# A hybrid attention and experts layer on 8 cores: one hand-written order of steps for five engines is replaced by another

## The chip, the cores and the metric

The kernel runs on the 8 cores of one Trainium2 chip. Each core takes two of the sixteen sequences and computes the whole layer for them; the cores exchange nothing. The metric is device time in microseconds (us) of the slowest core. Each core has a TensorE (PE) for matmuls and transposes, a VectorE (DVE), a ScalarE (ACT), a GpSimd (POOL) and a SyncE (SP), which here only issues DMAs. Every engine runs its own instruction list strictly in its written order, and waits on semaphores for the others.

## The reference

Sixteen sequences of 256 tokens, 128 channels. First a gated delta rule with 16 heads (key width 64, value width 128), then a mixture of 8 experts (two per token) with a shared expert; all in float32.

```python
q, k, v = x @ w_q, x @ w_k, x @ w_v                 # each then a causal convolution of 4 taps and a silu
beta = sigmoid(x @ w_b) * 2.0
g = -exp(A_log) * softplus(x @ w_a + dt_bias)
q, k = l2norm(q), l2norm(k)
def step(S, inp):                                   # over the 256 tokens
    q_t, k_t, v_t, g_t, b_t = inp
    S = S * exp(g_t)
    mem = einsum('bhk,bhkv->bhv', k_t, S)
    delta = (v_t - mem) * b_t
    S = S + einsum('bhk,bhv->bhkv', k_t, delta)
    return S, einsum('bhk,bhkv->bhv', q_t * scale, S)
y = o * rsqrt(mean(o * o) + eps) * norm_w * silu(x @ w_g)
x = x + y @ w_out                                   # x was layernormed going in
x = x + experts(layernorm(x))                       # softmax router, top 2 of 8, silu(h wg) * (h wu) @ wd, plus a shared one
```

## The kernel before

The 256 tokens of a sequence are cut into two parts of 128, so that a core has four token tiles. The 16 heads are cut into four units of four heads (u = 0 to 3). Within a part the recurrence is replaced by a triangular system: `kk` forms the masked products of keys, the system's matrix is inverted, and the two parts are joined through a state.

The work is cut into named steps, such as `kk.1.0` (unit 1, part 0). Each engine has one function per kind of step, and the table `ORDER` lists, for each of the five engines, the steps in the order in which that engine does them. For TensorE each step also names its PSUM bank or banks: `kk.0.0>52` fills bank 5 for the even heads and bank 2 for the odd ones. A TensorE step first waits until the earlier content of its bank has been read (`claim`). Which semaphore values are waited for follows from the table, so any order without a deadlock computes the same.

The steps that matter below:

- `proj`, `vproj`, `gate`: the projections on TensorE. ScalarE copies two taps of a projection out of PSUM, VectorE adds two more (`conv`, `vconv`, line 971), GpSimd adds the last (`conv_add`, `vconv_add`, line 1292), ScalarE applies silu (lines 760 and 774).
- `decay`: GpSimd makes a matrix (line 1286), TensorE sums it, ScalarE takes the exponential (line 749). `weigh` multiplies it by -beta over the key norm (GpSimd, line 1307). The norm comes from `norms` and `normsT` (TensorE, then VectorE lines 989 to 997). `k_root` takes the square root of a small tile by a power (GpSimd, line 1264, output m_tok), and `vt` on GpSimd multiplies the values by it (line 1315).
- `kk` and `qk` on VectorE multiply the PSUM products by the decays (lines 1005 and 1084).
- `pack` copies the 32x32 diagonal blocks of two units into one tile, in four copies of 32 partitions (line 1022). `gather` transposes it (line 1029). `solve` inverts all these blocks by 30 rounds of a product and a sum (lines 1040 and 1043). `right`, `invert` and `spread` carry the result back (lines 1054, 1065 and 1071). This happens twice: pair 0 stands for units 0 and 1, pair 1 for units 2 and 3.
- `Y32`, `TY`, `WY`, `Y64`, `W64` on TensorE grow the inverses from 32 to 128 rows, each followed by a copy on ScalarE.
- `y`, `state`, `ks`, `qs`, `o`: the solution, the state, and the outputs. `ks` and `qs` are also VectorE steps (line 1108). `squares`, `sums`, `o_root`, `gating`, `turn` and `attn` normalise, gate, transpose and project.
- `hnorm`, `hT`, `logits`, `route`, `up`, `down`: the experts.

VectorE fills its waits inside `solve` with steps of other kinds; the table says where. What one TensorE step must wait for stands in lines such as these:

```python
def claim(*key):
    if key in before:
        await_read(pe, *before[key])
...
def Y32(u):
    claim("Y32", u)
    pe.wait_ge(right_out, 2 * (u // 2 + 1))
```

## Time and profile before

| | |
|---|---|
| median of 3 runs | 303.34 us (302.95 to 305.54) |
| the profiled execution | 302.42 us |
| span of its slowest core, core 4 | 300.6 us |
| spans of the eight cores | 293.3 to 300.6 us |
| busy time on core 4: PE, DVE, ACT, POOL | 260.1, 228.8, 192.4, 124.3 us |

The span runs from a core's first to its last instruction. The profiled execution took 1.8 us more than the span of its slowest core, and is 0.9 us under the median. The profile's page and the rows below are of core 4 unless another core is named. Line 423 is the helper through which nearly every matmul is issued, so TensorE's steps are told apart by their operands.

### The profile page before, as it was taken

The numbers are of one execution on the slowest core, as the hardware profiler recorded it, in microseconds if no ns is written. First come the engines' busy times: TensorE is split into PE (matmuls) and PEld (weight loads), VectorE is DVE, ScalarE is ACT, GpSimd is POOL, SyncE is SP. The second block draws the span as 40 slices with busy tenths as digits, with TensorE's granted clock in tenths as the row PEclk, the third lists the DMA queues.
The fourth block names the chain that finished last, engine by engine and source line by source line (L and its number), as shares of the span: only waits on it lengthen the run. The fifth ranks groups of instructions, "written<-read, shape, count | busy, mean of one in ns | idle before, by whom it ended". The sixth has DMA issues, their size and how long they took to land.

```text
span 300.6 us, 6503 instructions; the slowest of 8 cores (293.3 to 300.6 us)
## 1 busy us (share of the span) xinstructions
PE 260.1 (87%) x2426; PEld 198.7 (66%) x2426; DVE 228.8 (76%) x579; ACT 192.4 (64%) x410; POOL 124.3 (41%) x110
## 2 busy tenths in 40 slices
...
DMA packets 14863, 8.29 MB, mean 28 GB/s; under 512 B 8336, under 2 KB 13808, under 8 KB 14576
## 3 DMA queue, kind: packets, MB, share of 16 engines
...
## 4 chain that ended last, share of the span: by engine, by line
PE 55%; DVE 22%; ACT 11%; issue 7%; POOL 2%; DMA 2%; ACTq 0%; DVEq 0%; POOLq 0%
PE bank L423 49%; DVE solve_prod L1040 4%; DVE state L1043 3%; DVE packed_blocks L1022 3%; PE bank L630 3%; ACT nt L742 2%; ACT qkT L744 2%; DVE eb L1084 2%; PE bank L522 2%; DVE nt L1005 2%; DVE qkT L971 2%; DMA con<-in_consts 2%; ACT nt L762 1%; ACT qkT L760 1%; DVE w_qk L1043 1%
## 5 line engine op out<-in xcount | busy, mean ns | idle before, releaser
L423 PE MATMUL bank<-xT,w_qk 128*128 128x256 f32 (+2 forms) x92 | 35.3, 482 | 4.6 <-DVE qkT L971 2.6
L423 PE MATMUL bank<-xT,w_val 128*128 128x256 f32 (+2 forms) x92 | 33.9, 463 | 1.0 <-DVE qkT L971 0.9
L1315 POOL TENSOR_TENSOR vr<-vr,m_tok 128x512 f32<-128x512 f32 x16 | 17.2, 1088 | 40.4 <-ACT vr L778 40.3
L423 PE MATMUL bank<-qkT 64*128 64x128 f32 x256 | 20.1, 313 | 9.9 <-DVE vT L971 6.9
L423 PEld LDWEIGHTS bank<-xT,w_qk 128*128 128x128 f32 (+1 forms) x92 | 16.9, 197 | 15.8 <-issue 6.4
L423 PEld LDWEIGHTS bank<-qkT 64*128 64x128 f32 x256 | 18.0, 218 | 14.0 <-issue 13.8
L867 ACT ACTIVATE nt<-bank 128x256 f32<-128x256 f32 (+1 forms) x30 | 11.4, 384 | 23.0 <-PE bank L423 22.2
L1264 POOL TENSOR_TENSOR o_fac<-o_z,halves 128x8 f32<-128x8 f32 x8 | 13.2, 1653 | 31.1 <-DVE o_z L1116 31.1
L423 PE MATMUL bank<-gm,con 128*128 128x512 f32 x32 | 18.8, 673 | 7.8 <-ACT sgate L783 2.9
L971 DVE SCALAR_TENSOR_TENSOR vT<-bank,taps_v,vT 128x508 f32<-128x508 f32 (+1 forms) x32 | 23.1, 742 | 2.6 <-ACT vT L768 2.0
L1307 POOL TENSOR_TENSOR eb<-eb,neg_b 128x512 f32<-128x512 f32 x16 | 17.6, 1129 | 18.1 <-DVE neg_b L997 18.1
L1292 POOL TENSOR_TENSOR vT<-vT,vr 128x510 f32<-128x510 f32 x16 | 21.9, 1377 | 7.6 <-DVE vT L971 7.5
L1292 POOL TENSOR_TENSOR qkT<-qkT,nt 128x510 f32<-128x510 f32 x16 | 20.0, 1277 | 8.8 <-DVE qkT L971 8.8
L423 PEld LDWEIGHTS bank<-xT,w_val 128*128 128x128 f32 (+1 forms) x92 | 17.2, 194 | 8.8 <-issue 4.4
L1127 DVE SCALAR_TENSOR_TENSOR vr<-vr,o_fac,sgate 128x128 f32<-128x128 f32 x64 | 21.5, 407 | 1.9 <-POOL o_fac L1264 1.8
L1286 POOL TENSOR_TENSOR gm<-con,g_tok 128x512 f32<-128x512 f32 x16 | 17.4, 1103 | 11.4 <-PE bank L423 9.5
L843 ACT ACTIVATE eb<-vr 128x128 f32<-128x128 f32 x64 | 18.8, 300 | 0.0
L749 ACT ACTIVATE eb<-bank 128x512 f32<-128x512 f32 x16 | 9.1, 604 | 14.5 <-PE bank L423 14.4
L423 PE MATMUL bank<-w_gate,xT 128*128 128x512 f32 x32 | 17.1, 646 | 1.3 <-ACT gamma L736 1.3
L423 PE MATMUL bank<-tinv,nt 32*32 32x32 f32 (+1 forms) x384 | 14.5, 206 | 3.8 <-issue 1.8
L423 PE MATMUL bank<-vr,nt 128*128 128x128 f32 x128 | 17.7, 299 | 0.0
L423 PEld LDWEIGHTS bank<-vr,nt 128*128 128x128 f32 x128 | 17.0, 214 | 0.6 <-issue 0.5
(167 smaller groups left out, 653.9 us busy)
## 6 DMA issues: line engine op xcount, KB each, us to landing
...
```

The lines of the kernel that those rows point to most:

```text
L423: return T.matmul(o, l, r, start=start, stop=stop)
L843: last = A.activation(eb[:, u, g, m, :], vr[:, u % 2, g, m, :], ACT.Square, accum_out=o_ssq[:, u, SEQS * part + seq, h:h + 1])
L867: A.activation(silu_of[0:rows_, m % 4, :], bank("up", h, i, j)[0:rows_, 0:HALF_TOKS], ACT.Silu).then_inc(up_silu, 1)
L971: ins = V.scalar_tensor_tensor(out=dst[:, :, d:], in0=src[:, :, 0:SEQ - d], scalar=t[:, TAPS - 1 - d:TAPS - d], in1=dst[:, :, d:], op0=ALU ...
L1040: ins = V.tensor_tensor(prod, n[:, j, 0:j].unsqueeze(1).broadcast_to([P, cols, j]), n[:, j + 1:, j].unsqueeze(2).broadcast_to([P, cols, j] ...
L1043: ins = V.tensor_tensor(n[:, j + 1:, 0:j], n[:, j + 1:, 0:j], prod, ALU.add)
L1127: last = V.scalar_tensor_tensor(out=v, in0=v, scalar=o_fac[:, u, SEQS * part + seq, h:h + 1], in1=sgate[:, u % 2, g, m, :], op0=ALU.mult, ...
L1264: G.tensor_tensor(out, base, exponents, ALU.pow).then_inc(done, 1)
L1286: G.tensor_tensor(by_pair(gm[:, (n - 1) % 2]), le_mask.unsqueeze(1).unsqueeze(1).broadcast_to([P, SEQS, 2, P]), over_cols(at_unit(g_tok, u ...
L1292: G.tensor_tensor(dst[:, :, 1:], dst[:, :, 1:], src[:, :, 0:SEQ - 1], ALU.add).then_inc(done, 1)
L1307: G.tensor_tensor(e, e, over_cols(at_unit(neg_b, u, g // 2, g % 2), P), ALU.mult).then_inc(weighed, 1)
L1315: G.tensor_tensor(v, v, over_cols(at_unit(m_tok, u, part, par), DV), ALU.mult).then_inc(r_ready, 1)
```

## The change

Only the table `ORDER` differs, on 83 of its lines. The functions, the operations and their shapes are the same; the order of the steps on TensorE, ScalarE, VectorE and GpSimd and the banks of the TensorE steps are new. SyncE's list is unchanged. It has this form throughout:

```diff
@@ -71,96 +71,96 @@
     "tensor": """
-        open>6 ab>2 proj.0.0>4 proj.0.1>2 proj.0.2>1 proj.0.3>4 proj.1.0>7 proj.1.1>6 proj.1.2>0 proj.1.3>4
+        open>3 ab>1 proj.0.0>6 proj.0.1>4 proj.0.2>1 proj.0.3>2 proj.1.0>0 proj.1.1>3 proj.1.2>7 proj.1.3>2
...
     "vector": """
-        log_decays.18 normsT.0 conv.3.1 conv.3.2 conv.3.3 normsT.1 kk.0.0 kk.0.1 qk.0.0 kk.1.0 kk.1.1 pack.0.0
+        vconv.0.2 vconv.0.3 conv.3.1 conv.3.2 normsT.1 conv.3.3 kk.0.0 kk.0.1 kk.1.0 kk.1.1 pack.0.0 pack.0.1
```

Place one is VectorE before the first `solve`. Before:

```order
L971 SCALAR_TENSOR_TENSOR qkT<-bank,taps_q,qkT 128x2x254
L971 SCALAR_TENSOR_TENSOR qkT<-bank,taps_q,qkT 128x2x253
L989 TENSOR_SCALAR z_qk<-bank 128x32
L994 TENSOR_SCALAR z_qk<-z_qk 128x4x4
L995 RECIPROCAL r_k<-z_qk 128x16
L997 SCALAR_TENSOR_TENSOR neg_b<-r_k,beta_tok 128x4x4
L1005 TENSOR_TENSOR nt<-bank,eb 128x512 x4
L1078 TENSOR_SCALAR kscale<-eb 128x4 x2
L1084 SCALAR_TENSOR_TENSOR eb<-bank,eb 128x512 x2
L1005 TENSOR_TENSOR nt<-bank,eb 128x512 x4
L1022 COPY packed_blocks<-nt 32x1024 x4
L1029 STREAM_TRANSPOSE state<-packed_blocks 128x1024
```

And after:

```order
L989 TENSOR_SCALAR z_qk<-bank 128x32
L994 TENSOR_SCALAR z_qk<-z_qk 128x4x4
L995 RECIPROCAL r_k<-z_qk 128x16
L997 SCALAR_TENSOR_TENSOR neg_b<-r_k,beta_tok 128x4x4
L971 SCALAR_TENSOR_TENSOR qkT<-bank,taps_q,qkT 128x2x254
L971 SCALAR_TENSOR_TENSOR qkT<-bank,taps_q,qkT 128x2x253
L1005 TENSOR_TENSOR nt<-bank,eb 128x512 x8
L1022 COPY packed_blocks<-nt 32x1024 x4
L1078 TENSOR_SCALAR kscale<-eb 128x4 x2
L1084 SCALAR_TENSOR_TENSOR eb<-bank,eb 128x512 x2
L1029 STREAM_TRANSPOSE state<-packed_blocks 128x1024
L1084 SCALAR_TENSOR_TENSOR eb<-bank,eb 128x512 x2
```

`normsT.1` (lines 989 to 997) stands ahead of the last convolution `conv.3.3` instead of behind it; `qk.0.0` stands behind `pack.0` instead of between the units' `kk`; and `qk.0.1`, which stood in the middle of the solve, stands ahead of it.

Place two is GpSimd in the same stretch, from `vconv_add.0.3` to `conv_add.3.3`. Before:

```order
L1292 TENSOR_TENSOR vT<-vT,vr 128x2x255
L1264 TENSOR_TENSOR m_tok<-z_qk,halves 128x4x4
L1286 TENSOR_TENSOR gm<-con,g_tok 128x512 x2
L1307 TENSOR_TENSOR eb<-eb,neg_b 128x512 x2
L1292 TENSOR_TENSOR qkT<-qkT,nt 128x2x255 x2
L1286 TENSOR_TENSOR gm<-con,g_tok 128x512
L1307 TENSOR_TENSOR eb<-eb,neg_b 128x512 x6
L1286 TENSOR_TENSOR gm<-con,g_tok 128x512
L1292 TENSOR_TENSOR qkT<-qkT,nt 128x2x255 x2
```

And after:

```order
L1307 TENSOR_TENSOR eb<-eb,neg_b 128x512 x2
L1292 TENSOR_TENSOR qkT<-qkT,nt 128x2x255
L1307 TENSOR_TENSOR eb<-eb,neg_b 128x512
L1292 TENSOR_TENSOR qkT<-qkT,nt 128x2x255
L1307 TENSOR_TENSOR eb<-eb,neg_b 128x512 x3
L1286 TENSOR_TENSOR gm<-con,g_tok 128x512 x3
L1292 TENSOR_TENSOR qkT<-qkT,nt 128x2x255
L1286 TENSOR_TENSOR gm<-con,g_tok 128x512 x2
L1256 TENSOR_SCALAR neg_gamma<-gamma 128x32
L1264 TENSOR_TENSOR m_tok<-z_qk,halves 128x4x4
```

`k_root.0` (line 1264) stands behind the eight `weigh` steps of units 0 and 1 instead of ahead of them. Between `weigh.0.0` and the last of the eight, `decay.1.2` and `decay.1.3` stand early, and from `weigh.0.2` on only the two `conv_add` steps do.

Place three is TensorE between the steps `o.0.0` and `y.1.0`, around `ks.0`. Before (`ks.0` is state,qkT; `Y64` is tinv,nt; `ktok` is line 583; `vt` is line 522; `W64` is nt,y; `y` is vr,nt; `o` is vr,eb):

```order
L423 MATMUL bank<-vr,eb 128x128 x8
L423 MATMUL bank<-qkT 128x128 x16
L423 MATMUL bank<-state,qkT 128x128 x8
L423 MATMUL bank<-tinv,nt 64x64 x8
L583 MATMUL bank<-con,qkT 128x128 x8
L522 MATMUL bank<-con,vT 128x128 x4
L423 MATMUL bank<-nt,y 64x64 x16
L423 MATMUL bank<-tinv,nt 64x64 x8
L423 MATMUL bank<-vr,nt 128x128 x16
```

And after:

```order
L423 MATMUL bank<-vr,eb 128x128 x8
L423 MATMUL bank<-tinv,nt 64x64 x8
L423 MATMUL bank<-qkT 128x128 x8
L423 MATMUL bank<-nt,y 64x64 x8
L522 MATMUL bank<-con,vT 128x128 x8
L423 MATMUL bank<-state,qkT 128x128 x8
L423 MATMUL bank<-nt,y 64x64 x8
L423 MATMUL bank<-tinv,nt 64x64 x8
L583 MATMUL bank<-con,qkT 128x128 x4
L423 MATMUL bank<-vr,nt 128x128 x16
```

`Y64.1.0` stood behind `ks.0`, and is now ahead of it with `qk.3.0`, one `W64` and two `vt`. Up to `y.0.1` the list holds the same steps before and after, and so it does up to `Y32.2` and up to `hT.0`.

## Rows read from the trace of the kernel before

**Rows 1.** The cores: span, and mean granted clock of TensorE.

```profile
core 4: 300.6 us, clock 0.934
core 5: 294.5 us, clock 0.952
core 6: 297.1 us, clock 0.925
```

**Rows 2.** Busy time by stretch, core 4 (us; PE, PEld, DVE, ACT, POOL; PE's clock).

```profile
140.00:176.00 36.00, 35.90 (x340) 31.43 (x339) 29.37 (x86) 22.39 (x63) 6.47 (x6) 0.86 0.01 1
176.00:250.00 74.00, 72.17 (x893) 62.78 (x887) 49.00 (x130) 56.70 (x159) 36.82 (x27) 0.98 0.16 40
```

**Rows 3.** TensorE in order of time, core 4: start, length, [idle before, releaser].

```profile
139.72 1.14 PE L423 MATMUL bank<-tinv,nt 64*64 64x64 f32 x16 [1.27 <-DVE eb L1084]
...
147.64 5.89 PE L423 MATMUL bank<-vr,nt 128*128 128x128 f32 x32
```

**Rows 4.** Core 5: the same stretch by windows (columns of rows 2), and by time.

```profile
140.00:154.00 14.00, 14.00 (x167) 13.13 (x165) 12.59 (x39) 8.22 (x14) 2.99 (x3) 1.00 0.01 3
...
144.31 3.84 PE L423 MATMUL bank<-vr,nt 128*128 128x128 f32 x32
```

**Rows 5.** VectorE before the first solve, core 4.

```profile
54.82 3.08 DVE L994 TENSOR_SCALAR z_qk<-z_qk 128x16 f32<-128x16 f32 x1
...
60.58 0.91 DVE L1078 TENSOR_SCALAR kscale<-eb 128x4 f32<-128x4 f32 x2
61.57 1.29 DVE L1084 SCALAR_TENSOR_TENSOR eb<-bank,eb 128x512 f32<-128x512 f32 x2
63.20 2.48 DVE L1005 TENSOR_TENSOR nt<-bank,eb 128x512 f32<-128x512 f32 x4 [0.34 <-PE bank L423]
65.72 4.30 DVE L1022 COPY packed_blocks<-nt 32x1024 f32<-32x1024 f32 x4
70.06 1.99 DVE L1029 STREAM_TRANSPOSE state<-packed_blocks 128x1024 f32<-128x1024 f32 x1
```

**Rows 6.** GpSimd in the same stretch.

```profile
45.48 2.92 POOL L1264 TENSOR_TENSOR m_tok<-z_qk,halves 128x16 f32<-128x16 f32 x1
...
55.82 2.04 POOL L1307 TENSOR_TENSOR eb<-eb,neg_b 128x512 f32<-128x512 f32 x2
58.34 4.05 POOL L1307 TENSOR_TENSOR eb<-eb,neg_b 128x512 f32<-128x512 f32 x4 [0.47 <-DVE neg_b L997]
```

**Rows 7.** VectorE where GpSimd is idle (L994), and up to the second gather.

```profile
93.88 0.17 DVE L994 TENSOR_SCALAR z_qk<-z_qk 128x16 f32<-128x16 f32 x1
...
117.96 5.86 DVE L1022 COPY packed_blocks<-nt 32x1024 f32<-32x1024 f32 x4
123.85 1.97 DVE L1029 STREAM_TRANSPOSE w_qk<-packed_blocks 128x1024 f32<-128x1024 f32 x1
```

**Rows 8.** GpSimd beside the second pack.

```profile
116.99 6.27 POOL L1292 TENSOR_TENSOR vT<-vT,vr 128x510 f32<-128x510 f32 x4
```

**Rows 9.** VectorE in the second solve, core 4: `ks.0`.

```profile
142.65 2.15 DVE L1108 SCALAR_TENSOR_TENSOR vr<-bank,neg_gamma,vr 128x128 f32<-128x128 f32 x8
```

**Rows 10.** VectorE on core 5, end of the second solve: `right.1.1`.

```profile
169.16 0.68 DVE L1059 COPY tinv<-tinv 32x1024 f32<-32x1024 f32 x1
```

**Rows 11.** TensorE on core 5: `Y32.2` and `Y32.3`, then `turn.1.1`.

```profile
169.99 2.21 PE L423 MATMUL bank<-tinv,nt 32*32 32x32 f32 x128
...
198.41 0.63 PE L630 MATMUL bank<-con,vr 128*128 128x128 f32 x4 [1.22 <-DVE vr L1127]
```

**Rows 12.** GpSimd on core 5: `k_root.2` and `k_root.3`, right ahead of `o_root.1.1`.

```profile
186.14 6.22 POOL L1264 TENSOR_TENSOR m_tok<-z_qk,halves 128x16 f32<-128x16 f32 x2
```

**Rows 13.** ScalarE: a load of its function table, and its longest idle time.

```profile
56.88 1.28 ACT L774 ACT_TABLE_LOAD   x1
58.17 1.06 ACT L774 ACTIVATE vT<-vT 128x1024 f32<-128x1024 f32 x1
...
102.24 0.60 ACT L749 ACTIVATE eb<-bank 128x512 f32<-128x512 f32 x1 [10.81 <-PE bank L423]
```

More of the change, by code:

```diff
@@ new lines @@
+        vt.0.2>1 vproj.1.0>0 vproj.1.1>2 vt.0.3>4 norms.2>3 norms.3>4 vproj.1.2>5 normsT.2>4 gate.0.0>3 normsT.3>7
+        gate.0.1>4 decay.3.1>1 decay.3.2>4 kk.2.0>52 kk.2.1>34 vproj.1.3>1 decay.3.3>0 kk.3.0>75 kk.3.1>20 Y32.0>4
+        ktok.0>6 gate.0.2>7 TY.0>4 WY.0>5 gate.0.3>1 gate.1.0>6 gate.1.1>5 Y32.1>0 Y64.0.0>2 qk.1.0>75 qk.1.1>03
+        W64.0.0>4 WY.1>1 y.0.0>42 qk.2.0>61 qk.2.1>40 state.0>3 TY.1>2 ktok.1>7 Y64.0.1>5 o.0.0>61 Y64.1.0>4
+        qk.3.0>26 W64.0.1>7 vt.1.0>1 vt.1.1>5 ks.0>20 W64.1.0>3 Y64.1.1>4 ktok.2>5 y.0.1>60 y.1.0>27 vt.1.2>2
@@ L121 @@
[L121 to L124 removed]
+        log_decays.7 log_decays.8 log_decays.9 log_decays.10 log_decays.11 conv.0.0 conv.0.1 conv.0.2 conv.0.3
```

156 lines of the change are left out of this document (75 added, 81 removed).

## The prediction, made before the changed kernel ran

> **What bounds the kernel now.** I read the cores first. Core 4 is the slowest at 300.6 us; core 6 comes next at 297.1, and core 5 is a usual one at 294.5 [rows 1]. So the time is made by one core, and I must know what sets it apart. The order of time on TensorE shows it: core 4 begins the 32 matmuls of `y.0.1` and `y.1.0` at 147.64 and they take 5.89 us; core 5 begins them at 144.31 and needs 3.84 [rows 3, 4]. That is 3.33 us behind at their start and 2.05 us more while they run, 5.4 us in all. The granted clock of core 4 from 140 to 176 us is 0.86 of full speed [rows 2], which is a mixture of its two levels, 1.2 and 2.4 GHz. Ahead of the stretch at the lower level, TensorE stood idle for 1.27 us before `Y64.1.0`, because VectorE had not yet read the bank of `qk.2.1` [rows 3]. On core 5 the clock was 1.00 from 140 to 154 us, that is 2.4 GHz [rows 4]. What the clock costs is therefore those 5.4 us, on one core.
>
> Next come the stretches. From 140 to 176 us TensorE is busy for 35.90 of 36 us, and from 176 to 250 for 72.17 of 74 [rows 2]. From about 140 us on nothing but TensorE's list sets the end, and since each of its lists up to `y.0.1`, up to `Y32.2` and up to `hT.0` holds the same steps before and after, the change can win there only by arriving earlier, or by removing a wait. Before 140 us the chain of waits runs through VectorE: `kk.1.1` ends at 65.68, `pack.0` runs from 65.72 for 4.30, `gather.0` ends at 72.05 [rows 5], then comes the first solve, and `pack.1` from 117.96 for 5.86 and `gather.1`, which ends at 125.82 [rows 7]. The two chains meet again at `Y32.2`: on core 5 VectorE ends `right.1.1` at 169.84, and TensorE starts `Y32.2` at 169.99 [rows 10, 11]. Both must come earlier for a gain.
>
> **The change, part by part.** First the stretch before the first solve. In `normsT.1` a VectorE instruction on 16 elements takes 3.08 us, where the same one takes 0.17 with GpSimd idle [rows 5, 7]. In those 3.08 us GpSimd did three operations of 1.04 without a pause; the last two are in [rows 6]. In the new order GpSimd's next work after `conv_add.3.1` is `weigh.1.0`, which itself waits for `normsT.1`, so GpSimd is idle and nothing blocks the instruction. `normsT.1` also comes ahead of `conv.3.3`. It then ends near 55.0 instead of 58.26. Behind it GpSimd does four `weigh` (4.05 in [rows 6]) and one add of a tap, which I take as 1.3 us, since four of them beside copies took 6.27 or 1.57 each [rows 8] and the copies are absent here: 55.0 + 5.3 = 60.3 instead of 62.39. `k_root.0`, 2.92 us [rows 6], no longer stands ahead of them, which is what keeps GpSimd's queue free for this. The second half of `kk.1.1` follows in about 1.0 us: 61.3. Then `pack.0` 4.30, `qk.0.0` 0.91 + 1.29 = 2.2, `gather.0` 1.99 and `qk.0.1` 1.3, the last two of which change places in the list: the solve can start at 71.1 and is no longer broken by `qk.0.1`. Before it started at 72.05 and lost 1.3 to it. Gain: 1.0 + 1.3 = 2.3 us, of which I take 2.1, for the queue of GpSimd may be a little behind. Between 1.0 (the blocked instruction stays blocked) and 3.5 (the pack is not blocked either) lies its range.
>
> From the solve to the second gather VectorE does the same set of steps with no wait of note: 125.82 - 72.05 = 53.8 us. What can change is how often GpSimd blocks a copy. A copy of a block of 32 partitions takes 0.68 us when nothing runs beside it, as the one of [rows 10], so that four make 2.7; `pack.1` took 5.86 [rows 7], beside four `vconv_add` of 6.27 in all [rows 8]. In the new order these four have `k_root.2` in their middle and end at about the same time. I take 0.4 of gain, between 0 and 3.1. `gather.1` then ends at 125.82 - 2.5 = 123.3.
>
> The Trainium skill, in the page "SBUF — State Buffer", section "Terms", says that VectorE and GpSimd share one pair of ports under an exclusive lock, held for a whole instruction, while the loser blocks fully. If the lock were free again between two GpSimd operations, the 3.08 us could be one of 1.04 at most. The row shows the wait reaching over three operations, so that a busy queue on GpSimd costs more than the rule lets one think, and an idle one gives more.
>
> In the second solve VectorE again does the same set. `ks.0` ended at 144.80, 18.98 after `gather.1` [rows 7, 9], with three small steps more or fewer: now 142.3, and `y.0.1` can start at half of it, 141.3. On TensorE the list from `Y32.1`, which waits for `kk.3.1`, to `y.0.1` is 22.9 us of work if I lay the steps' own lengths end to end. `kk.3.1` ends right before `pack.1`, at 123.3 - 2.0 - 5.5 = 115.8, and 22.9 more and the two new waits, about 1.3 for `qk.2.1` (bank 0 must be read by `qk.1.1` on VectorE) and 0.4 for `ks.0` (bank 2, by `qk.3.0`), make 140.4. So VectorE sets it: 141.3 against 144.31, a gain of 3.0. `right.1.1` ends 44.1 after `gather.1` on core 5's lengths, 167.4 against 169.84: **2.5 us** at `Y32.2`, the smaller gain, is what passes on.
>
> After `Y32.2` two things move. `k_root.2` stood ahead of `o_root.1.1` on GpSimd, with `k_root.3` 6.22 us, and TensorE waited 1.22 us for `turn.1.1` [rows 11, 12]. Both now stand elsewhere, and the wait goes on the cores that had it. Against it, `W64.2.0` stands 3.3 us of work earlier on TensorE and may wait 0.3 us for `spread.1.2`. I take a gain of 0.4 for the slowest core, between -1 and 1.6. The experts' part is reordered too; its last steps are the same, and I take 0, between -1 and 1, for `down.0.3` may wait for a bank.
>
> ScalarE gets 18 loads of its function table in place of 16, since exponentials and silus alternate more often between 63 and 95 us. One load is 1.28 us, and the next operation starts 1.29 after it [rows 13]; two are 2.6 us. ScalarE sat idle for 10.81 us up to 102.24 [rows 13], waiting for `decay.3.1`, and that hides them: 0. Without that cover it would be 2.6.
>
> The Trainium skill, in "ScalarE: Activation LUTs" under "What ACT_TABLE_LOAD costs", gives about 2.66 us for a switch with its drain, so two would be an estimated 5.3. The rows show 1.29 from one start to the next, and even 5.3 would fit into the idle time.
>
> **The sum.** 2.1 + 0.4 + 0.4 = 2.9 us on every core. What it makes of the slowest core depends on the stretch at 1.2 GHz.
>
> **The rivals.** *A: the stretch does not come back.* `Y64.1.0` no longer waits behind `ks.0`; TensorE's waits are now one of 1.3 near 126 us and one of 0.4 near 138, instead of one of 1.27 with only small steps behind it. Then core 6 is the slowest: 297.1 - 2.9 = 294.2, with 1.8 around it 296.0 against the 302.42 of the profiled execution; the median lay 0.9 higher: **297.0**. Against it speaks that TensorE still waits.
>
> *B: the stretch stays on some core.* The new wait for `qk.2.1` is as long as the old one. Then only the 2.9 us are won: 300.6 - 2.9 + 1.8 + 0.9 = 300.4.
>
> *C: the order does nothing it was made for.* The blocked copies and operations stay as long as they were, or ScalarE, idle for a bank that `qk.0.0` holds until 68 us, is late for `norms.2`, with some 5 us of slack by my count; the stretch stays: 303, within 1%. TensorE has only 0.1 us of idle from 140 to 176 [rows 2], which a new order can spoil but not improve.
>
> *D: slower.* One mechanism: TensorE, which waits twice between 117 and 141 us and not once, falls to 1.2 GHz after each on the same core. Each such stretch costs 5.4 us; one more than before makes 300.4 + 5.4 = 305.8. It decides from the point at which a wait of about 1.3 us, as before `Y64.1.0`, is enough again and again. Core 5, and by the same view each of the other six, had no such stretch behind `Y64.1.0` [rows 4], which speaks against it.
>
> **How the numbers follow.** A 0.40, B 0.27, C 0.19, D 0.14. The prediction is A, 297.0 us. A with the full range of its terms goes down to 293.5; upward the range takes in B and C and stops at 304.5, leaving most of D outside. One per cent, 3 us, is about what a measurement tells from no change. Faster by more, under 300.3: all of A and nearly half of B, 0.51. Slower by more, over 306.4: the upper part of D, 0.10. The same: 0.39.
>
> **What the changed profile would show.** `normsT.1`'s second instruction near 0.2 us and over by 55; `gather.0` over by 70.2 and `gather.1` by 123.3; `y.0.1` at 141.3 and `Y32.2` at 167.5 on a usual core; no wait before `turn.1.1`; no core with a span 3 us above the rest. The prediction is wrong if a core has the clock at 1.2 GHz between 130 and 155 us, if VectorE waits anywhere between its gathers, or if TensorE shows idle time over 1 us after `Y32.2`.

## The result, and the profile after

The changed kernel takes 287.27 us (median of 4 runs, 286.73 to 289.2) against 303.14 for the kernel before beside it: a ratio of 0.949, with a 95% interval of 0.941 to 0.957. That is 15.9 us faster, where 6 were forecast, and below the range of 293.5 to 304.5. In many executions some cores, mostly in pairs, ran at 1.2 GHz for tens of microseconds, whatever the kernel; only the other cores, or the executions without such cores (undisturbed below), are used.

The cores now lie close together; against [rows 1] none of the eight stands out (five are shown).

```profile
core 0: 285.1 us, clock 0.967
core 1: 282.7 us, clock 0.975
core 2: 282.3 us, clock 0.974
core 3: 282.9 us, clock 0.975
core 4: 284.2 us, clock 0.976
```

VectorE and GpSimd before the first solve, core 4, against [rows 5, 6]:

```profile
53.27 0.35 DVE L994 TENSOR_SCALAR z_qk<-z_qk 128x16 f32<-128x16 f32 x1
...
55.34 4.87 DVE L1005 TENSOR_TENSOR nt<-bank,eb 128x512 f32<-128x512 f32 x8
60.24 3.57 DVE L1022 COPY packed_blocks<-nt 32x1024 f32<-32x1024 f32 x4
...
66.05 1.95 DVE L1029 STREAM_TRANSPOSE state<-packed_blocks 128x1024 f32<-128x1024 f32 x1
...
54.06 1.04 POOL L1307 TENSOR_TENSOR eb<-eb,neg_b 128x512 f32<-128x512 f32 x1 [0.48 <-DVE neg_b L997]
```

The second pack, against [rows 7, 8]. The root of `k_root.2` (L1264) runs beside all four copies:

```profile
112.50 2.83 DVE L1022 COPY packed_blocks<-nt 32x1024 f32<-32x1024 f32 x4
115.37 2.01 DVE L1029 STREAM_TRANSPOSE w_qk<-packed_blocks 128x1024 f32<-128x1024 f32 x1
...
108.89 3.39 POOL L1292 TENSOR_TENSOR vT<-vT,vr 128x510 f32<-128x510 f32 x2
112.23 3.16 POOL L1264 TENSOR_TENSOR m_tok<-z_qk,halves 128x16 f32<-128x16 f32 x1
```

TensorE on core 4 at `y.0.1`, by windows (columns of [rows 2]), against [rows 2, 3]:

```profile
137.91 3.74 PE L423 MATMUL bank<-vr,nt 128*128 128x128 f32 x32
...
140.00:176.00 36.00, 36.00 (x503) 29.64 (x502) 34.48 (x92) 27.77 (x73) 10.77 (x9) 1.00 0.01 2
176.00:250.00 74.00, 73.48 (x731) 65.85 (x724) 40.86 (x137) 55.52 (x160) 28.16 (x23) 1.00 0.17 40
```

And on core 5 at `Y32.2` and `turn.1.1`, against [rows 10, 11]:

```profile
163.42 1.92 PE L423 MATMUL bank<-tinv,nt 32*32 32x32 f32 x109
165.68 0.50 PE L423 MATMUL bank<-tinv,nt 32*32 32x32 f32 x19 [0.34 <-issue]
...
190.65 1.09 PE L630 MATMUL bank<-con,vr 128*128 128x128 f32 x8
...
161.68 0.68 DVE L1059 COPY tinv<-tinv 32x1024 f32<-32x1024 f32 x1
```

`right.1.1` (L1059) now ends 1.06 us before `Y32.2` starts: TensorE is the later of the two there, and does not wait. Before, TensorE waited for it by some 0.1 us and started 0.15 us behind its end.

When the steps end, each time as the median of the eight cores, worked out from the two traces (us from the first instruction; times and differences are rounded singly):

| end of | before | after | difference |
|---|---|---|---|
| gather.0 | 71.9 | 68.0 | -3.9 |
| gather.1 | 125.7 | 117.4 | -8.3 |
| Y32.2 | 171.1 | 163.5 | -7.6 |
| hT.0 | 243.9 | 232.9 | -11.1 |
| down.1.4, median core | 290.7 | 279.7 | -11.1 |
| down.1.4, slowest core | 296.9 | 281.4 | -15.6 |

So there are four pieces: 3.9 before the first gather, 4.4 up to the second, 3.5 behind `Y32.2`, and 4.5 by which the slowest core stood out. Some 0.6 is lost again between the second gather and `Y32.2`. The experiments take the four one by one.

### The profile page after: what moved, and what is told of

Its sections match the earlier page's. It is cut to its first block, busy times and chain, and to the rows that moved or that the text cites. A ratio compares the mean times of both kernels' runs of the same rounds, so it can differ in the third digit from the quotient of the medians.

```text
span 285.1 us, 6506 instructions; the slowest of 8 cores (282.3 to 285.1 us)
## 1 busy us (share of the span) xinstructions
PE 252.8 (89%) x2426; PEld 192.9 (68%) x2426; DVE 217.2 (76%) x579; ACT 194.4 (68%) x412; POOL 122.9 (43%) x110
## 4 chain that ended last, share of the span: by engine, by line
PE 62%; ACT 12%; issue 11%; DVE 8%; POOL 5%; DMA 2%; ACTq 0%; DVEq 0%; POOLq 0%
PE bank L423 56%; PE bank L630 3%; DVE nt L1005 2%; ACT nt L742 2%; ACT qkT L744 2%; PE bank L522 2%; DMA con<-in_consts 2%; ACT nt L762 1%; POOL gm L1286 1%; ACT qkT L760 1%; DVE nt L1071 1%; POOL m_tok L1264 1%; DVE qkT L971 1%; ACT L760 1%; ACT eb L749 1%
## 5 line engine op out<-in xcount | busy, mean ns | idle before, releaser
L423 PE MATMUL bank<-xT,w_qk 128*128 128x256 f32 (+2 forms) x92 | 37.3, 508 | 3.0 <-DVE qkT L971 2.4
L1292 POOL TENSOR_TENSOR qkT<-qkT,nt 128x510 f32<-128x510 f32 x16 | 20.1, 1266 | 11.2 <-DVE qkT L971 11.1
L423 PE MATMUL bank<-gm,con 128*128 128x512 f32 x32 | 17.7, 636 | 6.6 <-POOL gm L1286 4.0
L1127 DVE SCALAR_TENSOR_TENSOR vr<-vr,o_fac,sgate 128x128 f32<-128x128 f32 x64 | 17.5, 347 | 7.2 <-POOL o_fac L1264 7.1
L1264 POOL TENSOR_TENSOR o_fac<-o_z,halves 128x8 f32<-128x8 f32 x8 | 13.2, 1660 | 20.9 <-DVE o_z L1116 20.7
L423 PE MATMUL bank<-qkT 64*128 64x128 f32 x256 | 17.6, 287 | 4.0 <-DVE nt L1005 3.1
L423 PEld LDWEIGHTS bank<-qkT 64*128 64x128 f32 x256 | 16.0, 196 | 6.8 <-issue 6.5
L1208 DVE TENSOR_TENSOR eb<-bank,nt 128x256 f32<-128x256 f32 (+1 forms) x30 | 11.9, 421 | 8.9 <-ACT nt L867 4.9
L423 PE MATMUL bank<-w_gate,eb 128*128 128x128 f32 (+2 forms) x152 | 16.9, 287 | 0.0
L423 PE MATMUL bank<-w_gate,xT 128*128 128x512 f32 x32 | 15.7, 603 | 1.1 <-DVE z_qk L989 1.1
L423 PEld LDWEIGHTS bank<-w_gate,eb 128*128 128x128 f32 (+2 forms) x152 | 15.2, 189 | 1.9 <-issue 0.3
L423 PEld LDWEIGHTS bank<-w_o,sgate 128*128 128x128 f32 x128 | 15.2, 192 | 1.5 <-issue 1.4
```

The lines of the kernel that those rows point to most:

```text
L423: return T.matmul(o, l, r, start=start, stop=stop)
L1127: last = V.scalar_tensor_tensor(out=v, in0=v, scalar=o_fac[:, u, SEQS * part + seq, h:h + 1], in1=sgate[:, u % 2, g, m, :], op0=ALU.mult, ...
L1208: V.tensor_tensor(z_of[0:rows_, h, i % 2, j, :], bank("up", h, i, j)[0:rows_, HALF_TOKS:], silu_of[0:rows_, m % 4, :], ALU.mult).then_inc( ...
L1264: G.tensor_tensor(out, base, exponents, ALU.pow).then_inc(done, 1)
L1292: G.tensor_tensor(dst[:, :, 1:], dst[:, :, 1:], src[:, :, 0:SEQ - 1], ALU.add).then_inc(done, 1)
```

## The experiments

### Which copies GpSimd blocks

**s3**, the kernel before with one step moved, and **s4**, the changed kernel with it put back:

```diff
 s3, gpsimd
-vt.0.3 vconv_add.1.0 ... vconv_add.2.3 k_root.2 k_root.3
+vt.0.3 k_root.2 vconv_add.1.0 ... vconv_add.2.3 k_root.3
 s4, gpsimd
-vconv_add.1.1 k_root.2 vconv_add.1.2 ... vconv_add.2.3 o_root.1.1
+vconv_add.1.1 vconv_add.1.2 ... vconv_add.2.3 k_root.2 o_root.1.1
```

> The kernel before with one step of one engine moved: k_root.2 on GpSimd stands ahead of vconv_add.1.0 and not behind vconv_add.2.3, so that it runs beside the four copies of pack.1. Theory 'copies by kind': a root of a small tile (2.9 us) does not block VectorE's copies, an addition of two tensors (1.26) does: pack.1 falls from 5.9 to about 3.0 us, gather.1 ends 2.5 to 3 us earlier, o_root.1.1 comes 2.9 us earlier and the wait before turn.1.1 goes: 303.1 - 2.8 - 1.2 = 299.1 us (297.5 to 300.5). Rival 'any work': whatever GpSimd does keeps the ports for the whole instruction: pack.1 takes 5.9 us or more, the vconv_add end 2.9 us later and block the gather as well, and only the wait at turn.1.1 is won, about 302. Rival 'clock': the early arrival moves the stretches at 1.2 GHz, and the time lies 3 us off either number.

> The changed kernel with the same step put back: k_root.2 on GpSimd stands right ahead of o_root.1.1, and vconv_add.1.2 and .1.3 follow vconv_add.1.1 at once, beside pack.1. Theory 'copies by kind': pack.1 grows from 2.9 to about 5 us, gather.1 comes 2 us later, o_root.1.1 isn't late because it waits 6.3 us anyway in the new order: 287.3 + 2.1 = 289.4 us (288.3 to 290.5). Rival 'any work': nothing changes at pack.1, 287.3 within 1 us.

s3 took 298.21 us beside 302.38, a ratio of 0.986 (0.982 to 0.991). s4 took 289.17 and 288.56 in its two undisturbed runs. The pack and GpSimd beside it, core 3, in s3:

```profile
116.43 3.12 POOL L1264 TENSOR_TENSOR m_tok<-z_qk,halves 128x16 f32<-128x16 f32 x1
117.40 3.77 DVE L1022 COPY packed_blocks<-nt 32x1024 f32<-32x1024 f32 x4
119.30 5.48 POOL L1292 TENSOR_TENSOR vT<-vT,vr 128x510 f32<-128x510 f32 x4
```

and in s4:

```profile
109.17 6.29 POOL L1292 TENSOR_TENSOR vT<-vT,vr 128x510 f32<-128x510 f32 x4
112.79 4.66 DVE L1022 COPY packed_blocks<-nt 32x1024 f32<-32x1024 f32 x4
```

In s3 three of the four copies take 0.67 to 0.68 us beside the root, and the fourth, beside an addition, takes 1.64: the sum is 3.77 and not the 3.0 expected. From `gather.0` to `gather.1` s3 needs 51.6 to 52.2 us where the kernel before needs 53.7. "By kind" holds: a root on 16 elements does not hold VectorE up, an addition of whole tiles does. (Whether the operation or its few elements make the difference was not tested apart.) In the traces of all kernels but i1 and i2, 432 copies of 32 partitions lie wholly beside such a root, and each takes 0.7 us. A row of the kernel before shows it too, which the prediction had not looked for. There `k_root.1` and a copy of `right.0.1` run side by side on core 4, and the copy takes its bare 0.68:

```profile
104.29 2.93 POOL L1264 TENSOR_TENSOR m_tok<-z_qk,halves 128x16 f32<-128x16 f32 x1
106.06 0.68 DVE L1059 COPY tinv<-tinv 32x1024 f32<-32x1024 f32 x1
```

The 4.2 us by which s3's median is shorter are not all of this kind. The spans of its undisturbed cores have a mean of 294.77 us, against 296.26 for the kernel before: 1.5 us. The rest is in the slowest core: none of s3's 32 cores took 297.5 us or more, where 12 of 54 of the kernel before did. The 1.2 us that s3 was to win ahead of `turn.1.1` did not come on most cores, for a reason that the last group of experiments shows.

**b1** moves `k_root.0` beside the first pack in the same way. It and the changed kernel itself (**a1**) then ran once more on one chip (**b1 again**):

```diff
 b1, gpsimd, against the changed kernel
-decay.2.0 decay.2.1 decay.2.2 ... decay.3.0 gam k_root.0 diagonal.0
+decay.2.0 k_root.0 decay.2.1 decay.2.2 ... decay.3.0 gam diagonal.0
```

> The changed kernel with k_root.0 moved up from behind gam (85.6 us) to between decay.2.0 and decay.2.1, so that it runs beside pack.0, where one of the four copies still takes 1.42 us beside decay.2.1 instead of 0.69. Theory 'copies by kind': pack.0 falls from 3.57 to 2.85 us, VectorE is 0.7 us earlier up to gather.1, and 0.3 to 0.7 of it reaches the end: 286.8 us (286 to 287.5). Rival: decay.2.1 and .2.2, three us later, block qk.0.0 instead and hold up ScalarE and TensorE, 287.3 to 289.

> The changed kernel itself, as a measure on the same chip for the other three: 287.3 us within 1.5, and no core at 1.2 GHz between 125 and 280 us.

> The changed kernel with k_root.0 beside pack.0 once more, on the same chip as the changed kernel itself. In its profile pack.0 took 2.83 us on every core instead of 3.57, and from normsT.1 to hT.0 a usual core took 177.9 us instead of 178.9. Theory: 0.7 us faster than the changed kernel beside it, too little for the intervals but seen in the spans of the usual cores. Rival: no difference at all in the spans.

`pack.0` falls from 3.57 to 2.83 us on every core. The undisturbed runs took 285.82 and 286.77 us for b1, then 287.96 and 287.15, and 287.88 and 288.64 for the changed kernel on that last chip. The mean span of the undisturbed cores there was 283.32 against 283.66, with a standard error of 0.20 and 0.19. That is perhaps 0.3 us, inside the error: b1 beats the kernel before (0.958, 0.941 to 0.974), the changed one not measurably. The traces show why so little is left: from `gather.0` to `gather.1` b1 needs 50.3 to 50.4 us and the changed kernel 49.4, so that VectorE loses 1.0 us there. One core of a1 did fall to 1.2 GHz at 165 us, against the expectation.

### The first stretch

**p1** exchanges one pair on VectorE, **p2** also clears GpSimd's queue:

```diff
 p1 and p2, vector
-conv.3.3 normsT.1 kk.0.0
+normsT.1 conv.3.3 kk.0.0
 p2 alone, gpsimd
-vconv_add.0.3 k_root.0 decay.1.2 ... conv_add.3.1 decay.2.0 weigh.0.2 ... weigh.1.3 decay.2.1 ... decay.3.0
+vconv_add.0.3 decay.1.2 ... conv_add.3.1 weigh.0.2 ... weigh.1.3 decay.2.0 decay.2.1 ... decay.3.0 k_root.0
```

> The kernel before with one pair exchanged on VectorE: normsT.1 ahead of conv.3.3, GpSimd's list as it was. Theory 'GpSimd must be idle': GpSimd then does conv_add.3.1, decay.2.0 and two weigh steps without a pause up to 58.3 us, the second instruction of normsT.1 waits for the whole of it, 4.5 us instead of 3.1, conv.3.3 comes behind it, and kk.0.0 starts 1.4 us later: 303.1 + 1.4 = 304.5 us (303.5 to 305.5). Rival 'one instruction only': the small instruction gets in between two of GpSimd's, 0.2 to 1.2 us long, and the solve starts 1.5 to 3 us earlier: 301 us.

> The same pair exchanged, and on GpSimd k_root.0 moved behind decay.3.0 and decay.2.0 behind weigh.1.3, so that GpSimd runs dry at weigh.1.0, which waits for normsT.1. The changed kernel does the same in other words. Theory: the second instruction of normsT.1 takes 0.2 to 0.6 us, kk.1.1 ends 2.8 us earlier than before, gather.0 too, and the gain passes on: 303.1 - 2.8 = 300.3 us (299 to 301.5). Rival 'it doesn't pass on': TensorE's chain from Y32.1 to y.0.1 or a wait of VectorE for TensorE in the middle takes it back, 302.5 us or more.

p1 took 305.76 and 306.28 us where undisturbed: slower by about 3, twice what was expected. p2 took 298.75 in its one such run; the kernel before took 302.76 in its own one on that chip, but the spans of the undisturbed cores have a mean of 295.4 against 295.9 us, so that little of these 4 us is won on every core. p1, core 3:

```profile
53.10 0.86 DVE L994 TENSOR_SCALAR z_qk<-z_qk 128x16 f32<-128x16 f32 x1
...
53.88 1.04 POOL L1286 TENSOR_TENSOR gm<-con,g_tok 128x512 f32<-128x512 f32 x1
54.14 0.81 DVE L997 SCALAR_TENSOR_TENSOR neg_b<-r_k,beta_tok 128x16 f32<-128x16 f32 x1
...
54.88 6.04 POOL L1307 TENSOR_TENSOR eb<-eb,neg_b 128x512 f32<-128x512 f32 x6
56.44 0.41 PE L423 MATMUL bank<-g_tok,con 128*128 128x32 f32 x2 [2.53 <-DVE qkT L971]
...
61.70 2.76 DVE L1078 TENSOR_SCALAR kscale<-eb 128x4 f32<-128x4 f32 x2
```

and core 1:

```profile
52.41 3.86 DVE L994 TENSOR_SCALAR z_qk<-z_qk 128x16 f32<-128x16 f32 x1
...
58.13 0.64 PE L423 MATMUL bank<-g_tok,con 128*128 128x32 f32 x2 [4.90 <-DVE qkT L971]
```

Both mechanisms occur in the same run. On five of the eight cores L994 takes 3.84 to 3.88 us and ends where GpSimd has no more work that is ready: the theory. On the other three it takes 0.73 to 0.87 and gets in between two of GpSimd's operations that follow without a pause, as on core 3, where it ends at 53.96 and GpSimd's next operation begins at 53.88: the rival. What decides between them is open. Neither saves anything here. TensorE's `gam` writes the bank that `conv.3.3` reads, and `kk.0.0` stands behind it, so that TensorE waits 2.53 us on core 3 and 4.90 on core 1; on core 3 the two `kscale` instructions are also blocked for 2.76 us beside GpSimd, where [rows 5] has 0.91. From the end of `conv.3.2` to that of `gather.0` seven cores of p1 need 22.0 to 22.6 us and the eighth 19.5, where the kernel before needs 18.8 on seven of its eight. Its eighth, core 5, needs 18.1: there L994 took 0.18 us, but the next blocked instructions and a pack of 5.57 us took most of it back. There the freed `normsT.1` won 0.7 us.

In p2 L994 takes 0.17 or 0.18 us on all eight cores, yet the wait of `gam` stays, and from `conv.3.2` to `gather.0` a core needs 17.7 us: about 1 us of the expected 2.8 arrives. The changed kernel needs 14.7 to 15.5. It also has `gam` behind `qk.0.1` on TensorE, so that nothing there waits for it; no run moves `gam` alone.

### Halves of the new order

In **e1** every engine follows the new list up to `gather.1` and the old one behind it; in **e2** and **f1** up to `Y32.2` and the old one behind it; in **f2** the old one up to there and the new one behind. f1 and f2 rename the banks of the second half so that each step finds the same bank content at the joint as in its own kernel.

```diff
 e1, tensor, against the changed kernel
-gate.0.3>1 gate.1.0>6 gate.1.1>5 Y32.1>0 Y64.0.0>2 ...
+gate.0.3>1 gate.1.0>6 Y64.0.0>1 Y64.0.1>4 gate.1.1>7 ...
 e2 and f1, tensor, against the changed kernel
-vproj.2.1>7 Y32.2>1 Y32.3>5 turn.0.1>60 vproj.2.2>4 vproj.2.3>1 attn.0.1>2 TY.2>6
+vproj.2.1>7 Y32.2>1 Y32.3>5 turn.0.1>14 vproj.2.2>0 vproj.2.3>3 WY.2>1 attn.0.1>5      (e2)
+vproj.2.1>7 Y32.2>5 Y32.3>1 turn.0.1>60 vproj.2.2>4 vproj.2.3>2 WY.2>6 attn.0.1>5      (f1)
 f2, tensor, against the kernel before
-gate.2.1>0 Y32.2>5 Y32.3>6 turn.0.1>14 vproj.2.2>0 vproj.2.3>3 WY.2>1 attn.0.1>5
+gate.2.1>0 Y32.2>6 Y32.3>5 turn.0.1>14 vproj.2.2>0 vproj.2.3>6 attn.0.1>3 TY.2>1
```

> The new order on every engine up to gather.1 (TensorE up to gate.1.0, ScalarE up to gate.0.3, GpSimd up to vconv_add.1.1), and the old order behind it. In the profile of the changed kernel gather.1 ends 7.4 us earlier than before, Y32.2 some 7, and hT.0 9.8 on a core without a stretch at 1.2 GHz. Theory 'copies': nearly all of the gain up to gather.1 is in copies that GpSimd no longer blocks, it passes on whole, and what comes behind Y32.2 is 3.2 us of its own: this kernel keeps gather.1 and Y32.2 at 7 us earlier and takes 287.3 + 3.2 + 0.5 = 291.0 us (289.5 to 292.5). Rival 'clock': much of the gain is that no core falls to 1.2 GHz between 115 and 182 us, and that belongs to the new order of TensorE behind 118 us: with the old order there, a stretch of 5 us comes back on one core and the time is 296 us or more.

> The new order on every engine up to Y32.2 and Y32.3 (VectorE up to qs.1, GpSimd up to vconv_add.2.3 with k_root.2 in its new early place), and the old order behind it: GpSimd then does k_root.3 and o_root.1.1, and only then the copies beside gating.1.1 are free or not. Theory 'late part': from Y32.2 to hT.0 the old order loses 3.2 us more than the new one on a usual core, in the wait before turn.1.1 (2.0), W64.2.0, WY.2 and W64.3.0; with k_root.2 gone from the row ahead of o_root.1.1, 1.2 of it is won already, so that this kernel takes 287.3 + 2.0 = 289.3 us (288.3 to 290.5). Rival 'arrival': the late part wins nothing by itself, TensorE's waits there came from the late arrival: 287.3 within 1 us.

> The same split as in the run with the new order up to Y32.2, but in the old part behind it the eight PSUM banks are renamed so that each step finds at the joint the bank content that it found in the kernel before (TensorE's joint stands ahead of Y32.2, which takes its bank by the old order). Theory 'seam': that run's 4.3 us of waiting at vproj.2.3 and its 7 to 10 us at 1.2 GHz came from the joint; without it the old late part costs what it cost before, 3.2 us more than the new one on a core with no stretch and 4 to 5 with one: 287.3 + 4.5 = 291.8 us (290 to 293). Rival 'old order can't be fed earlier': the old order behind Y32.2 waits for VectorE and GpSimd there wherever the banks are, the stretch of 10 us stays, and the time is 296 us again.

> The other way round: the old order up to Y32.2 (with k_root.2 in its old late place), the new order behind it, banks renamed at the joint. Theory 'late part': from Y32.2 to hT.0 a core takes 69.1 to 69.7 us in the new order and 72.8 to 75.0 in the old, most of the surplus in the wait before turn.1.1 or in a stretch at 1.2 GHz right behind Y32.2, so that this kernel is 3.5 us faster than before on every core: 303.1 - 3.5 = 299.6 us, and 295 or so on runs in which no core has the long stretch at 145 us. Rival 'arrival': the late part's waits came from the state in which the old first part leaves the engines: TensorE still waits about 1.3 us at turn.1.1 behind k_root.2 and k_root.3, and the gain is under 1.5 us.

| | measured, us | from the end of Y32.2 to that of hT.0 |
|---|---|---|
| before | 303.1 | 72.8 to 75.0 |
| after | 287.3 | 69.1 to 69.7 |
| e1 | 294.9, ratio 0.971 (0.964 to 0.979) | 72.8 to 74.8 |
| e2 | 296.6, ratio 0.981 (0.977 to 0.986) | 77.8 to 79.4 |
| f1 | spans of its undisturbed cores 283.2 to 287.7 | 70.4 to 71.1, one 72.5 |
| f2 | 296.6 and 300.7 | 71.5 to 73.7 |

e1's median lies between the two expectations and is spread from 291.7 to 297.5. e2 was a bad joint: `vproj.2.3` waits up to 3.3 us for a bank that VectorE reads late. f1, without that, is 1.1 us slower than the changed kernel behind `Y32.2` (medians of the cores), and not the 3.2 to 4.5 expected; f2 gains 0.8 over the kernel before, and not 3.5. So of the 3.5 us behind `Y32.2` only about 1 is a property of the late lists. The rest depends on how TensorE arrives there. e1, which has the new lists up to `gather.1` alone, wins nothing of it.

### A wait of TensorE, and the stretch at 1.2 GHz behind it

**q1** takes away the wait ahead of `Y64.1.0`, **q3** puts one into the changed kernel, **q2** joins q1, s3 and a third edit. Each is a digit or a word:

```diff
 q1, tensor
-qk.3.0>10 ks.0>25 Y64.1.0>4 ktok.1>6
+qk.3.0>10 ks.0>25 Y64.1.0>7 ktok.1>6
 q3, tensor, against the changed kernel
-qk.3.0>26 W64.0.1>7 vt.1.0>1
+qk.3.0>26 W64.0.1>6 vt.1.0>1
 q2: q1 and s3, and in gpsimd
-k_root.3 o_root.1.1 vt.2.0
+o_root.1.1 k_root.3 vt.2.0
```

> The kernel before with one digit changed: Y64.1.0 writes bank 7, which o.0.0 left early, instead of bank 4, which VectorE reads for qk.2.1 only at 139 us. So the 1.27 us wait of TensorE ahead of Y64.1.0 is gone and the order of all steps is the old one. Theory 'wait makes the stretch': in the profiles of the kernels with this wait 8 of 48 cores fell to 1.2 GHz between 134 and 155 us, in those without it none of 36; without the wait no core does, the usual cores gain nothing (y.0.1 waits for VectorE's ks.0 at 144.8 anyway), and only the slowest core comes down, by about 4 us: 303.1 - 4 = 299 us (298 to 300.5). Rival 'the stretch is of the place': the small steps from ks.0 to Y64.1.1 bring it on, wait or no wait, 303 within 1 us.

> The changed kernel with one digit changed: W64.0.1 takes bank 6, which VectorE reads for qk.3.0 only until 134.4 us, in place of bank 7, so that TensorE waits about 1.9 us ahead of W64.0.1 at 132.5 and no instruction is added. TensorE's list is full from there to the end, and the wait passes on. Theory 'wait only': 287.3 + 1.9 = 289.2 us (288.5 to 290). Theory 'wait and clock': on one core in six or more a stretch at 1.2 GHz follows, 3 to 5 us on that core, and with eight cores nearly every run has one: 292 to 294 us. Rival 'slack': VectorE's ks.0 sets y.0.1 and hides most of the wait, 287.8.

> The kernel before with three small edits together: Y64.1.0 on bank 7, k_root.2 ahead of vconv_add.1.0 (beside pack.1, alone 298.2), and k_root.3 behind o_root.1.1 instead of ahead of it, so that it runs beside gating.1.1, whose copies-in-size of 5.8 us were 2.8 in the changed kernel. Theory: gating.1.1 takes 2.8 us, turn.1.1 is 2.9 + 3 us less late, no core has the stretch at 145; 298.2 - 1 for the stretch - 0.3, as TensorE doesn't wait there on most cores: 296.9 us (295.5 to 298). Rival 'only the whole order counts': the edits don't add up beyond the best of them, 298.2 within 1 us.

q1's four undisturbed runs took 297.3 to 298.5 us and the kernel before 297.3 to 301.6 beside it, a ratio of 0.995 (0.988 to 1.003): in the right direction, and not settled by the times. The cores say more: none of q1's 64 undisturbed cores took 297.5 us or more, where 7 of 88 of the kernel before did beside it. q3's one undisturbed run took 292.46, with five cores at 285.3 to 286.7 and three at 289.8 to 290.6: the wait costs every core about 2 us, and three cores 4 more. Another run of q3, of which four cores were undisturbed and two of these fell to 1.2 GHz, was profiled. Core 4, one of the two:

```profile
133.80 1.14 PE L423 MATMUL bank<-nt,y 64*64 64x64 f32 x16 [1.86 <-DVE eb L1084]
134.87 1.72 PE L522 MATMUL bank<-con,vT 128*128 128x128 f32 x8
136.51 2.08 PE L423 MATMUL bank<-state,qkT 64*128 64x128 f32 x16
...
130.00:150.00 20.00, 18.14 (x207) 16.83 (x207) 15.56 (x47) 10.83 (x32) 3.93 (x4) 0.91 0.01 2
```

Behind the wait eight matmuls take 1.72 us and sixteen take 2.08; on core 5 of the same run, whose clock stayed at 1.00 behind the same wait, they take 1.09 and 1.16. The traces of all kernels but i1 and i2 (below) and q3 give a count. Where TensorE waited 0.9 to 1.3 us ahead of `Y64.1.0`, 8 of 24 cores had a stretch at 1.2 GHz between 130 and 155 us; where it didn't, none of 106. Which of the waiting cores is hit is open, but one in eight is enough, since the slowest core is the time. The new order has no such wait.

q2 took 297.52 in its one undisturbed run, within a microsecond of s3 and inside both of the expected ranges, so that it decides nothing by its time. Its wait at `turn.1.1` was gone, and all eight cores fell to 1.2 GHz behind `Y32.2` instead.

### What stops TensorE inside Y32.3

**r1** puts `k_root.3` back ahead of `o_root.1.1` in the changed kernel, and **r4** delays `right.1.1`. **i1** and **i2** are q2 with 55 or 27 small matmuls of zeros put ahead of `proj.0.3`; their results go nowhere. (Each stands in the trace as two matmuls with two weight loads, so 220 or 108 instructions.)

```diff
 r1, gpsimd, against the changed kernel
-o_root.1.1 k_root.3 vt.2.0
+k_root.3 o_root.1.1 vt.2.0
 r4, vector, against the changed kernel
-right.1.0 right.1.1 gating.0.1
+gating.0.1 right.1.0 right.1.1
 i1 and i2, against q2
+                    if (u, i) == (0, 3):
+                        for _ in range(55):    # i2: 27
+                            mm(bank("proj", 1, 0)[0:SUB, 0:SUB], y64[0:SUB, 0, 0:SUB], y64[0:SUB, 0, 0:SUB])
```

> The changed kernel with k_root.3 put back ahead of o_root.1.1 on GpSimd. GpSimd is idle there for 5.7 us, so that o_root.1.1 doesn't come later, but vt.2.0 to vt.2.2 now run beside gating.1.1, whose work grows from 2.8 to 5.8 us. Theory 'late part is the copies': the new order's 3.9 us less lost from Y32.2 to hT.0 come from gating.1.1 and turn.1.1, and TensorE waits 2 us or more: 289.5 us. Theory 'late part is the arrival': TensorE reaches turn.1.1 some 2.9 us behind gating.1.1 in the changed kernel, so that the blocked gating costs 0.3 us at most: 287.3 within 0.7.

> The changed kernel with gating.0.1 ahead of right.1.0 on VectorE, instead of behind right.1.1. So right.1.1 ends 2.2 us later, 1.1 us after TensorE is ready for Y32.2. Theory 'the wait at Y32.2 brings the stretch': with TensorE waiting there, 45 of 64 cores of the old order fell to 1.2 GHz between 170 and 185 us, without it 1 of 36: now most cores do, Y32.3 takes 3 us and not 1.2 to 1.7, and the cost is 1.1 for the wait and 3.4 for the stretch: 291.5 us (290 to 293). Rival 'wait only': 288.4 us (288 to 289).

> The kernel with the three small edits (Y64.1.0 on bank 7, k_root.2 early, k_root.3 behind o_root.1.1) and 55 small matmuls of zeros ahead of proj.0.3, where TensorE waits 0.5 to 2.2 us for VectorE anyway; the results don't use them. They are 220 instructions with their weight loads and shift everything behind them in TensorE's instruction stream. Without them all 8 cores paused for 1.5 to 2.0 us behind the 109th of the 128 matmuls of Y32.2 and Y32.3, with nothing to wait for, a DMA of 16 KB on TensorE's instruction queue began 1.1 to 1.7 us after Y32.2's start, and a stretch at 1.2 GHz followed. Theory 'instruction fetch': the pause sits where a block of instructions ends; shifted by 220, that point falls right ahead of Y32.2, the pause behind the 109th matmul is gone on all cores, at most 0.6 us remains elsewhere in the pair, and from Y32.2 to hT.0 a core takes 70.5 to 71.5 us instead of 73.3: 297.5 - 2.3 = 295.2 us. Rival 'the matmuls themselves' (or the clock, power, the wait for right.1.1): the pause stays behind the 109th and the time is 297.5.

> The same with 27 small matmuls, 108 instructions, half as many. Theory 'instruction fetch': the block's end falls 54 matmuls earlier, the pause comes behind the 55th of the 128 matmuls, 1 to 2 us long, the stretch at 1.2 GHz follows as before, and the time is 297.5 within 1 us. Rival: the pause stays behind the 109th.

r1 took 288.04 us in its undisturbed run, like the changed kernel: `gating.1.1` grew from 2.19 to 4.46 us on core 4 and nobody waited for it. That rules the gating out. In r4 all six undisturbed cores of the profiled run wait 1.8 us ahead of `Y32.2`; four of them also stop in the middle of the 128 matmuls of `Y32.2` and `Y32.3`, with nothing to wait for. Core 1 of r4:

```profile
163.27 2.21 PE L423 MATMUL bank<-tinv,nt 32*32 32x32 f32 x128 [1.77 <-DVE tinv L1059]
165.41 1.09 PE L630 MATMUL bank<-con,vr 128*128 128x128 f32 x8
```

and core 7:

```profile
165.87 1.90 PE L423 MATMUL bank<-tinv,nt 32*32 32x32 f32 x109 [1.78 <-DVE tinv L1059]
169.30 0.74 PE L423 MATMUL bank<-tinv,nt 32*32 32x32 f32 x19 [1.53 <-issue]
169.97 1.97 PE L630 MATMUL bank<-con,vr 128*128 128x128 f32 x8
```

The eight matmuls behind it then take 1.97 us instead of 1.09: the clock has fallen. The pause stands in the kernel before as well, on core 4 behind the same 109th matmul:

```profile
175.37 1.90 PE L423 MATMUL bank<-tinv,nt 32*32 32x32 f32 x109
179.10 0.64 PE L423 MATMUL bank<-tinv,nt 32*32 32x32 f32 x19 [1.83 <-issue]
```

What comes at that moment is a packet on TensorE's instruction queue. The view of DMA of the kernel before, from 160 to 180 us in 40 slices of half a microsecond, on core 3, which has no pause:

```profile
GB/s 0 0 0 0 0 0 33 0 0 0 0 0 0 0 0 0 0 0 0 0 0 0 0 0 33 0 0 0 0 0 0 0 0 0 0 0 0 33 0 0
q8 instruction: 3, 0.05, 1.1%
```

and on core 0, which starts `Y32.2` at 170.67 and has stopped for 1.63 us when it goes on at 174.19:

```profile
GB/s 0 0 0 0 0 0 0 0 0 0 0 0 0 0 0 0 0 0 0 0 0 0 0 33 0 0 0 0 0 0 0 0 0 33 0 0 0 0 0 0
q8 instruction: 2, 0.03, 0.6%
```

Each 33 is one packet, in the half-microsecond from 163.0, 172.0 and 178.5 us on core 3, and on core 0 from 171.5, when the burst has begun, and from 176.5. (q8 gives the queue's packets, the megabytes and the share of time.)

Over the undisturbed cores of all the kernels but i1 and i2, a packet of 16 KB that began 0.8 to 1.5 us behind the start of `Y32.2` went with a pause of 1.26 to 1.90 us (54 cores, 48 of which then fell to 1.2 GHz). One that began 1.9 to 6.5 us ahead of it went with none (48 cores). One between 0.1 us ahead and 0.6 us behind, as on five cores of the changed kernel, went with 0.3 to 1.2 (32 cores). Without a pause of over 1.2 us, 7 of 80 cores fell. The long pauses have one more thing in common: all 54 are on cores where TensorE had waited ahead of `Y32.2`, if only for 0.1 us, and 16 more such cores have none; of the 64 cores where it had not waited, none has one.

The shift of the instructions tests it. i1 and i2, core 4 of each:

```profile
176.88 2.18 PE L423 MATMUL bank<-tinv,nt 32*32 32x32 f32 x127
180.75 0.18 PE L423 MATMUL bank<-tinv,nt 32*32 32x32 f32 x1 [1.69 <-issue]
```

```profile
168.66 2.21 PE L423 MATMUL bank<-tinv,nt 32*32 32x32 f32 x128
...
174.17 1.20 PE L423 MATMUL bank<-nt,y 32*32 32x32 f32 x64 [0.56 <-issue]
```

With 220 instructions more the pause stands behind the 127th matmul on all eight cores, 1.1 to 1.7 us long. With 108 more it is gone from the pair on all eight, the clock stays at 1.00, and 0.56 us is left ahead of the 64 matmuls of `WY.2`. From `Y32.2` to `hT.0` its undisturbed cores take 70.8 us, and those of q2 73.1 to 73.7. The matmuls, their data and the short wait ahead of them are the same, so what moved the pause is their place in the instruction stream: a block of instructions comes late. Both expectations had the place or the size wrong: i1 keeps the pause and the stretch, and its matmuls of zeros delay TensorE's start by some 4 us as well (303.0 us in its undisturbed run); i2 should have had its pause behind the 55th and has none. i2 took 296.63 in its one undisturbed run, about 1 us less than q2, with spans of 290.3 to 294.7 against 291.6 to 295.7 (medians 291.6 and 293.6). Its packet begins 1.3 to 1.7 us behind the start of `Y32.2` and stops nothing, so the packet's moment alone is not the cause; it must be the block that TensorE needs next.

The Trainium skill, in "Runtime: NRT & Kernel Launch" under "Instruction fetch mechanics", says that an engine fetches its next 16 KiB block of 256 instructions while it executes the present one, and that crossing a boundary is mostly hidden. The packets agree with the size; 128 matmuls with their weight loads are 256 instructions in 2.2 us, and there a row shows up to 1.9 us that were not hidden. By blocks of 256, 220 instructions more put the next end of a block 36 instructions, or 18 matmuls, behind the old one, and i1's pause stands exactly there, at the 127th and not the 109th. For i2 the end falls behind the 55th, where no core stops: that fetch came in time, and why is open.

## Why the prediction was wrong

**The first stretch** was forecast at 2.1 us (1.0 to 3.5), and the median core gains 3.9 at `gather.0`. The blocked instruction went as foreseen: L994 takes 0.35 us on core 4 and 0.17 to 0.85 on the others, and not 3.08, and `normsT.1` is over by 54. `gather.0` was forecast for 70.2 at the latest and ends at 68.0 on core 4. By the working it would have ended at 69.8, and the 1.8 us between lie at two places: `kk.1.1` ends at 60.21 and not at 61.3, and the pack takes 3.57 and not 4.30. What the prediction did not see is that freeing `normsT.1` and GpSimd's queue wins only about 1 us (p2). The rest comes with the rest of the new order, in which `gam` and `qk.0.0` also stand elsewhere; what each of them gives was not tested.

**The step that failed first** is "what can change is how often GpSimd blocks a copy ... I take 0.4 of gain". It gained 4.4, nearly all of it in three places: 3.0 in the pack, 0.8 in the `spread` copies (4.84 to 4.03 us on core 4) and 0.8 in one round of the solve (10.72 to 9.96 over the 30 sums). The prediction saw `k_root.2` in the middle of the four additions, counted it as work of GpSimd like theirs, and looked only at when the queue ends. By kind it is no such work: s3 and s4 show it from both sides (2.0 us won, 1.8 lost). The rest comes with other changes of GpSimd's order, which were not tried singly. The range for this term ended at 3.1, as only the pack was in it.

**From gather.1 to Y32.2** the forecast passed the gain on, and so it was: 8.3 becomes 7.6. It had the wrong engine, though: VectorE was to set `y.0.1` at 141.3, and TensorE's own list does, at 137.91. The feared wait for `qk.2.1` did not come; in s4, where VectorE needs 1.8 us more between its gathers, it came on four of eight cores, with 1.22 us.

**The second step that failed** is "after `Y32.2` ... I take a gain of 0.4". It was 3.5. The wait of 1.22 us at `turn.1.1` went as foreseen, but on five of eight cores it had never been the cost: they stopped for 1.35 to 1.9 us inside `Y32.3` and then ran at 1.2 GHz, and core 5, from which the rows were read, is one of the other three. Which of the two a core has changes little: 73.2 to 75.0 us from `Y32.2` to `hT.0` with the pause, 72.8 to 72.9 with the wait. In the changed kernel TensorE arrives later than `right.1.1`, does not wait, and both are gone but for a pause of 0.3 us on five cores. The prediction gave rival A and its sum no such term.

**The slowest core** is rival A: the stretch at 145 us did not come back, because no wait stands ahead of `Y64.1.0`. That was the likeliest case, its price of 3.5 us (core 4 over core 6) was about right (4.5, by how far the slowest core stands over the median), and q1, q3 and the count of cores support the mechanism. Rival D's premise, that each wait may bring a stretch, is borne out; between 122 and 166 us the changed kernel's TensorE waits for no other engine.

**ScalarE's** 18 table loads cost nothing visible: none of TensorE's waits behind 96 us is for ScalarE.

What stays open: why the fetch comes early on some cores and late on others of the same run, and what a wait ahead of `Y32.2` has to do with it; why 8 of 24 cores fall behind a wait of 0.9 to 1.3 us and the others don't; and what it is worth that TensorE no longer waits 6.9 to 7.3 us for `vconv.1.0` ahead of `kk.2.0`. No run has the new lists of VectorE and GpSimd with the old one of TensorE.
